# Neighbour attention: spreading undivided exponentials and dividing through one minus the mask

### What is the reference?

```python
out1 = conv2d(x, conv2_w, conv2_b, PAD)
mask = jax.nn.sigmoid(conv2d(x, mask_w, mask_b, PAD))
xm = x * mask
q = conv2d(xm, q_w, q_b, 0)
k, v = conv2d(pad_x, k_w, k_b, 0), conv2d(pad_x, v_w, v_b, 0)      # pad_x: xm with a margin of 1
sims = [jnp.sum(q * k[:, :, i:i + H, j:j + W], axis=1) for i in range(3) for j in range(3)]
attn = jax.nn.softmax(jnp.stack(sims, axis=-1), axis=-1)
out2 = sum(attn[..., n][:, None] * v[:, :, i:i + H, j:j + W] for n, (i, j) in taps)
return out1 * mask + (1.0 - mask) * out2
```

### What was edited?

The exponentials are split, turned and spread without the division. Their sum and its reciprocal are formed behind the split; the reciprocal (20 values for each of 84 partitions) is split, turned and spread by itself, and multiplied into one minus the mask; the summed values are multiplied by that product. As the value bias can no longer be added ahead of that product (it is not divided), GpSimd adds it to the residual map and takes it from the bias of `c2`: `vb * (1 - mask) = vb - vb * mask`. On ScalarE the copy of the turned exponentials goes ahead of the eviction of `c2`, and six products of zeros behind `c2` are dropped.

```diff
             conv3(PB, W["c2"], 0, XROWS, 1).then_inc(S["c2_mm"], 1)
-            idle(6, 6)
             pe.wait_ge(S["near_lo"], 1)
...
+            def inverse_turned():
+                pe.wait_ge(S["near_lo"], 2)
+                for r in range(NBLKS):
+                    mm = nc.tensor.transpose(psum[0:PIECES * 4, 0, :].bitcast(BF16)[:, r * NBLK:(r + 1) * NBLK],
+                                             inv3[:, r].rearrange("p a j -> p (a j)"), identb[0:NBLK, 0:NBLK])
+                mm.then_inc(S["nt_mm"], 1)
+            def inverse_spread():
+                pe.wait_ge(S["nt_ev"], 2)
+                nc.tensor.matmul(psum[:, 2, 0:XW], ones_sb[0:PIECES * 4, TAPS * 128:(TAPS + 1) * 128], inv_t[:, :],
+                                 start=True, stop=True).then_inc(S["bc_mm"], 1)
...
             for k, n in enumerate(V_ORDER):
+                if k == 1:
+                    inverse_turned()
                 for m in SPREADS_BEFORE[k]:
                     spread(m)
+                if k == 3:
+                    inverse_spread()
                 values_of(n)
```

VectorE:

```diff
             dve.wait_ge(S["near_exp"], 1)
+            nc.vector.tensor_copy(hi, near[:, :, :]).then_inc(S["near_split"], 1)
+            nc.vector.tensor_tensor(rest[:, :, :], near[:, :, :], hi, ALU.subtract).then_inc(S["near_split"], 1)
+            nc.vector.tensor_copy(mid, rest[:, :, :]).then_inc(S["near_split"], 1)
+            nc.vector.tensor_tensor(lo, rest[:, :, :], mid, ALU.subtract).then_inc(S["near_lo"], 1)
             nc.vector.tensor_reduce(sm, a, AX.X, ALU.add).then_inc(S["near_sum"], 1)
             nc.vector.reciprocal(rc, sm).then_inc(S["near_rec"], 1)
-            nc.vector.tensor_tensor(a, a, rc.unsqueeze(2).to_broadcast([NBLK, NBLKS * 4, TAPS]), ALU.mult
-                                    ).then_inc(S["near_split"], 1)
-            nc.vector.tensor_copy(hi, near[:, :, :]).then_inc(S["near_split"], 1)
-            nc.vector.tensor_tensor(rest[:, :, :], near[:, :, :], hi, ALU.subtract).then_inc(S["near_split"], 1)
-            nc.vector.tensor_copy(mid, rest[:, :, :]).then_inc(S["near_split"], 1)
-            nc.vector.tensor_tensor(lo, rest[:, :, :], mid, ALU.subtract).then_inc(S["near_lo"], 1)
+            nc.vector.tensor_copy(inv_hi, inv).then_inc(S["near_split"], 1)
+            nc.vector.tensor_tensor(inv_rest, inv, inv_hi, ALU.subtract).then_inc(S["near_split"], 1)
+            nc.vector.tensor_copy(inv_mid, inv_rest).then_inc(S["near_split"], 1)
+            nc.vector.tensor_tensor(inv_lo, inv_rest, inv_mid, ALU.subtract).then_inc(S["near_lo"], 1)
...
+            dve.wait_ge(S["bc_mm"], TAPS + 1)
+            dve.wait_ge(S["unmask"], 1)
+            nc.vector.tensor_tensor(inv_mask[:, :], psum[:, 2, 0:XW], unmask[:, :], ALU.mult).then_inc(S["inv_mask"], 1)
             dve.wait_ge(S["v_mm"], len(V_ORDER))
-                nc.vector.scalar_tensor_tensor(mixed[:, c], psum[:, 6, c], vcol("vb"), unmask[:, c], ALU.add, ALU.mult
+                nc.vector.tensor_tensor(mixed[:, c], psum[:, 6, c], inv_mask[:, c], ALU.mult
```

ScalarE and GpSimd:

```diff
-            act.wait_ge(S["c2_mm"], 1)
-            nc.scalar.activation(plain[:, :], psum[:, 1, 0:XW], ACT.Identity, bias=vcol("c2b")
-                                 ).then_inc(S["c2_act"], 1)
             act.wait_ge(S["nt_mm"], 1)
             nc.scalar.copy(near_t[:, :], psum[0:PIECES * 36, 2, :].bitcast(BF16)[:, 0:XW]).then_inc(S["nt_ev"], 1)
+            act.wait_ge(S["c2_mm"], 1)
+            nc.scalar.activation(plain[:, :], psum[:, 1, 0:XW], ACT.Identity, bias=V2[:, 11:12]
+                                 ).then_inc(S["c2_act"], 1)
+            act.wait_ge(S["nt_mm"], 2)
+            nc.scalar.copy(inv_t[:, :], psum[0:PIECES * 4, 0, :].bitcast(BF16)[:, 0:XW]).then_inc(S["nt_ev"], 1)
...
+            nc.gpsimd.tensor_tensor(V2[:, 11:12], vcol("c2b"), vcol("vb"), ALU.subtract).then_inc(S["scaled"], 1)
...
-                    nc.gpsimd.tensor_copy(inner(PC, r0, nr)[at:at + 32], src).then_inc(S["xr_copy"], 1)
+                    nc.gpsimd.tensor_scalar(inner(PC, r0, nr)[at:at + 32], src,
+                                            V[lanes, VCOL["vb"]:VCOL["vb"] + 1], None, ALU.add
+                                            ).then_inc(S["xr_copy"], 1)
```

More of the change, by code:

```diff
@@ L212, in program @@
         V = sb("vectors", [128, len(VEC)])
-        V2 = sb("scaled_vectors", [128, 11])
+        V2 = sb("scaled_vectors", [128, 12])
         tab_sb = sb("act_tables", [128, 3 * THR_SETS * 32], F16)
-        ones_sb = sb("tap_ones", [128, TAPS * 128], F16)
+        ones_sb = sb("tap_ones", [128, (TAPS + 1) * 128], F16)
         fix16 = sb("ident_and_copies_f16", [128, 2 * 128], F16)
@@ L303, in program @@
         near3 = sb("near_parts", [NBLK, NBLKS, PIECES, 4 * TAPS], BF16)
+        inv3 = sb("near_inverse_parts", [NBLK, NBLKS, PIECES, 4], BF16)
+        inv_t = sb("near_inverse_turned", [PIECES * 4, XW], BF16)
+        inv_mask = sb("inverse_times_unmask", [128, XW])
         near_t = sb("near_turned", [PIECES * 4 * TAPS, XW], BF16)
@@ L392, in program @@
             near_split    near_lo nt_mm nt_ev c2_mm c2_act plain_a plain_ready
-            bc_mm wv_ready pair_ready v_mm mixed
+            bc_mm inv_mask wv_ready pair_ready v_mm mixed
             h_mm xh_ready scr0 scr1 rep_in0 rep_in1 rep_mm rep_act rep_dve mask_set sign_set above a_mm t1_ready b_mm t3_ready c_mm f_ready
@@ L460, in _ @@
                     first = 1 if h == 0 else 0
-                    nc.gpsimd.tensor_copy(inner(PC, r0, nr)[at:at + 32],
-                                          src[:, first:first + nr, 1 + q:1 + q + SIDE - 1:2]).then_inc(S["xr_copy"], 1)
+                    lanes = slice(MAIN[h].start + 32 * p, MAIN[h].start + 32 * p + 32)
+                    nc.gpsimd.tensor_scalar(inner(PC, r0, nr)[at:at + 32],
+                                            src[:, first:first + nr, 1 + q:1 + q + SIDE - 1:2],
+                                            V[lanes, VCOL["vb"]:VCOL["vb"] + 1], None, ALU.add
+                                            ).then_inc(S["xr_copy"], 1)
             pool.wait_ge(S["xr_copy"], 8)
@@ L1219, in _ @@
             dve.wait_ge(S["near_exp"], 1)
+            nc.vector.tensor_copy(hi, near[:, :, :]).then_inc(S["near_split"], 1)
+            dve.wait_ge(S["near_split"], 1)
+            nc.vector.tensor_tensor(rest[:, :, :], near[:, :, :], hi, ALU.subtract).then_inc(S["near_split"], 1)
+            dve.wait_ge(S["near_split"], 2)
+            nc.vector.tensor_copy(mid, rest[:, :, :]).then_inc(S["near_split"], 1)
+            dve.wait_ge(S["near_split"], 3)
+            nc.vector.tensor_tensor(lo, rest[:, :, :], mid, ALU.subtract).then_inc(S["near_lo"], 1)
             nc.vector.tensor_reduce(sm, a, AX.X, ALU.add).then_inc(S["near_sum"], 1)
@@ L1223, in _ @@
             dve.wait_ge(S["near_rec"], 1)
-            nc.vector.tensor_tensor(a, a, rc.unsqueeze(2).to_broadcast([NBLK, NBLKS * 4, TAPS]), ALU.mult
-                                    ).then_inc(S["near_split"], 1)
-            dve.wait_ge(S["near_split"], 1)
-            nc.vector.tensor_copy(hi, near[:, :, :]).then_inc(S["near_split"], 1)
-            dve.wait_ge(S["near_split"], 2)
-            nc.vector.tensor_tensor(rest[:, :, :], near[:, :, :], hi, ALU.subtract).then_inc(S["near_split"], 1)
-            dve.wait_ge(S["near_split"], 3)
-            nc.vector.tensor_copy(mid, rest[:, :, :]).then_inc(S["near_split"], 1)
-            dve.wait_ge(S["near_split"], 4)
-            nc.vector.tensor_tensor(lo, rest[:, :, :], mid, ALU.subtract).then_inc(S["near_lo"], 1)
+            inv = rc.rearrange("p (n j) -> p n j", j=4)
+            inv_rest = rest[:, :, 0:4]
+            inv_hi, inv_mid, inv_lo = (inv3[:, :, n, :] for n in range(PIECES))
+            nc.vector.tensor_copy(inv_hi, inv).then_inc(S["near_split"], 1)
+            dve.wait_ge(S["near_split"], 4)
+            dve.wait_ge(S["near_lo"], 1)
+            nc.vector.tensor_tensor(inv_rest, inv, inv_hi, ALU.subtract).then_inc(S["near_split"], 1)
+            dve.wait_ge(S["near_split"], 5)
+            nc.vector.tensor_copy(inv_mid, inv_rest).then_inc(S["near_split"], 1)
+            dve.wait_ge(S["near_split"], 6)
+            nc.vector.tensor_tensor(inv_lo, inv_rest, inv_mid, ALU.subtract).then_inc(S["near_lo"], 1)
             for n, t in enumerate(TAP_ORDER):
@@ L1238, in _ @@
                 nc.vector.tensor_tensor(rows(weighted[:, n, :]), rows(spread_out), neighbour(t), ALU.mult).then_inc(S["wv_ready"], 1)
+            dve.wait_ge(S["bc_mm"], TAPS + 1)
+            dve.wait_ge(S["unmask"], 1)
+            nc.vector.tensor_tensor(inv_mask[:, :], psum[:, 2, 0:XW], unmask[:, :], ALU.mult).then_inc(S["inv_mask"], 1)
+            dve.wait_ge(S["inv_mask"], 1)
             dve.wait_ge(S["v_mm"], len(V_ORDER))
-            dve.wait_ge(S["unmask"], 1)
             for r0, nr in D_CHUNKS:
                 c = cols(r0, nr)
```

(16 more changed lines are left out.)

### What did one profiled run look like?

How to read it: one execution, slowest core, us unless ns; L and a number is a source line. 1 busy time by engine, 2 the same in 40 slices (tenths; PEclk the granted TensorE clock), 3 DMA queues, 4 the chain that set the end, 5 groups by cost and what they waited for, 6 DMA issues and landing times.

```text
span 148.7 us, 3357 instructions; the slowest of 8 cores (146.9 to 148.7 us)
## 1 busy us (share of the span) xinstructions
PE 128.0 (86%) x1398; PEld 68.5 (46%) x1398; DVE 89.2 (60%) x204; ACT 71.5 (48%) x143; POOL 33.6 (23%) x48
## 2 busy tenths in 40 slices
PE   5996798997959598999998779999898899778791
PEld 3553576664414344444438655333435466132250
DVE  5379923267751267686846532938565943797951
ACT  3537850155281759685835275712103605954400
POOL 8528600000000000000004301600582103970300
PEclk9999999999999999999999999999999999999999
DMA  5899810000000000000000000000000000164001
GB/s 124 223 284 315 289 38 4 0 4 4 0 0 4 0 0 0 0 0 0 4 0 4 0 4 0 0 0 4 0 0 0 2 4 0 50 115 109 4 0 54
DMA packets 4510, 6.13 MB, mean 41 GB/s; under 512 B 768, under 2 KB 3344, under 8 KB 4496
## 3 DMA queue, kind: packets, MB, share of 16 engines
q1 hardware_dynamic: 4320, 5.91, 14.1%
q10 hardware_dynamic: 176, 0.02, 0.1%
HBM read 5.52 MB, written 0.40 MB: 40 GB/s over the span
## 4 chain that ended last, share of the span: by engine, by line
PE 56%; DVE 24%; ACT 7%; issue 4%; DMA 4%; SPq 2%; POOL 1%; DVEq 0%; ACTq 0%
PE psum L698 22%; DVE reached L1268 4%; PE psum L516 4%; PE psum L522 3%; DVE near_products L1202 3%; PE psum L903 3%; PE psum L763 2%; DMA weighted<-scratch 2%; PE psum L636 2%; PE psum L528 2%; DMA qk_weights<-qk 2%; PE psum L852 2%; SPq L422 1%; POOL weighted L485 1%; DVE weighted L1238 1%
## 5 line engine op out<-in xcount | busy, mean ns | idle before, releaser
L698 PE MATMUL psum<-keys_and_wv_then_pairs,w_w 128*64 128x392 f32 (+4 forms) x144 | 25.6, 506 | 2.1 <-DVE keys_and_wv_then_pairs L1128 1.5
L698 PEld LDWEIGHTS psum<-keys_and_wv_then_pairs,w_w 128*64 128x64 f32 x144 | 11.6, 135 | 15.8 <-issue 12.9
L903 PE MATMUL psum<-reached,act_tables 128*32 128x392 f16 (+2 forms) x288 | 14.4, 308 | 3.3 <-DVE reached L1268 3.2
L461 POOL COPY map_c<-keys_and_wv_then_pairs 32x392 f32<-32x392 f32 (+1 forms) x8 | 3.0, 370 | 63.0 <-DVE keys_and_wv_then_pairs L1157 62.6
L528 PE MATMUL psum<-idle_zeros 128*128 128x256 bf16 x91 | 14.5, 296 | 1.0 <-DVE table_warmer L989 1.0
L698 PE MATMUL psum<-keys_and_wv_then_pairs,w_dw 128*64 128x336 f32 (+2 forms) x48 | 8.6, 506 | 2.9 <-DVE keys_and_wv_then_pairs L1121 1.8
L528 PEld LDWEIGHTS psum<-idle_zeros 128*128 128x128 bf16 x91 | 8.3, 105 | 5.7 <-issue 3.1
L903 PEld LDWEIGHTS psum<-reached,act_tables 128*32 128x32 f16 x288 | 5.7, 95 | 9.9 <-DVE reached L1268 5.9
L1507 ACT ACTIVATE argument<-psum,vectors 128x392 f16<-128x392 f32 (+2 forms) x6 | 3.0, 532 | 14.8 <-PE psum L873 8.5
L495 POOL TENSOR_SCALAR above_first_break<-argument 128x392 f16<-128x392 f16 (+2 forms) x6 | 7.0, 1185 | 12.7 <-ACT argument L1507 12.7
L1136 DVE TENSOR_SCALAR keys_and_wv_then_pairs<-psum,vectors 64x392 f32<-64x392 f32 (+5 forms) x15 | 8.2, 547 | 2.2 <-PE psum L698 2.1
(11 more groups left out here) (195 smaller groups left out, 235.3 us busy)
## 6 DMA issues: line engine op xcount, KB each, us to landing
weighted<-scratch SPq DMA_DIRECT2D x8, 98.0 KB, 3.0
w_l<-pack_l SPq DMA_DIRECT2D x1, 576.0 KB, 10.0
w_dw<-pack_dw SPq DMA_DIRECT2D x2, 256.0 KB, 8.6
w_gate<-pack_gate SPq DMA_DIRECT2D x1, 464.0 KB, 8.2
x_windows<-xw SPq DMA_DIRECT2D x2, 196.0 KB, 3.0
x_parity<-xp SPq DMA_DIRECT2D x1, 392.0 KB, 4.8
near_products<-xq SPq DMA_DIRECT2D x1, 392.0 KB, 7.1
w_w<-pack_w SPq DMA_DIRECT2D x2, 192.0 KB, 8.6
```

The lines of the kernel that those rows point to most:

```text
L698: mm = nc.tensor.matmul(psum[MAIN[h], bk, 0:n * SIDE], w[:, x, h, :], maps[h][:, span(h, first, n, entries), x:x + SIDE], start=(x == 0 an ...
L903: mm = nc.tensor.matmul(psum[32 * j:32 * j + 32, bk, 0:n], tab[:, coef, s, :], masks[:, u % 2, s, j, 0:n], start=(s == 0), stop=(coef == 0 ...
```

### What were the times without the change?

| | |
|---|---|
| time, median of 3 runs | 150.77 us (150.62 to 151.09) |
| profiled execution, its own time | 150.82 us |
| its span, slowest core (all cores) | 148.7 us (146.9 to 148.7) |
| busy TensorE / VectorE / ScalarE / GpSimd | 86% / 60% / 48% / 23% |
| granted clock of TensorE, by core | 0.998 to 1.0 |

### Did it help?

The edit saved 0.67% of the run time.

The kernel became faster. Its median is 150.3 us, that of the kernel before on the same chips 151.09 us; the ratio is 0.9933, with a 95% interval of 0.9912 to 0.9954. That is 1.0 us, with an interval of 0.7 to 1.3 us. Executions in which one die ran at a granted clock of 0.82 to 0.89 (one of the ten of the kernel after, at 165.19 us) are left out of every ratio here. The means of the others, 151.17 us before and 150.15 us after, lie 1.0 us apart, the medians 0.8 us.

A forecast was written before the change was run, and what follows sets the result against it. The prediction took one serial chain, from exponentials through VectorE's steps, turning and spreading to value products, to set the end. 0.9 - 0.2 - 0.25 gave about 0.45 to 0.5 us gained: 150.28 us, range 149.85 to 150.8.

The forecast's parts named there:

- the forecast gain, 0.45 to 0.5 us: Whole kernel: 0.9 us from the earlier turning, less 0.2 for the weighting's delay and 0.25 for TensorE's insertions.
- nothing else sets the end in this stage: Exponentials to value products: one serial chain, so what is taken off it should reach the kernel's end; no separate size.
- 1.06 us of VectorE's work goes, of which 0.9 us count: Ahead of the turning: sum, reciprocal and division go, 1.06 us; TensorE's plain convolution until 103.32 leaves 0.9 us.
- sum, reciprocal and four small steps of VectorE then delay the first weighting by 0.2 us: Before weighting: VectorE ends some 0.2 us after the first spread lands, so the weighting gains 0.7 us.
- TensorE's insertions give 0.25 us back: Fifth spread to value products: the reciprocal's five turnings (0.44 us) and spread (0.23 to 0.35 us) lose an estimated 0.25 us.
- the three terms: Sum for the whole change: 0.9 us at the turning, minus 0.2 at the weighting, minus 0.25 for TensorE's insertions.

### Why was the prediction right in direction and too low in size?

**The main cause.** The kernel is faster because VectorE's sum, reciprocal and division left the one serial chain between the exponentials and the first spread. In the traces the turning of the exponentials starts 1.97 us behind them in place of 2.95, and the stage from the exponentials to the next layer's first argument takes 11.60 us in place of 12.41, the same on all 8 cores within 0.02 us. That is 0.81 us of the 1.0 us (0.7 to 1.3) that the timed runs show. With the sum and the reciprocal put back ahead of the split, and only the division left out, the stage took 12.22 us; with the two changes of order alone, on the kernel before, 12.43 us. The time forecast, 150.28 us, met the measured 150.3 so closely by luck: the kernel before measured 151.09 us this time and not 150.77, and the forecast gain, 0.45 to 0.5 us, was only half of the timed 1.0 us.

**That nothing else sets the end in this stage, so that what is taken off its chain reaches the end: held, as far as the traces follow it.** From the next layer's first argument to the last layer's last argument both kernels took 14.72 to 14.73 us, so the 0.81 us arrive there whole. The two profiled spans, 148.7 and 148.6 us, hide the gain, because the last layer's trip of its arguments through memory took 7.45 us in the execution profiled after the change and 6.63 in the one before; that the gain reaches the end is shown by the timed runs.

**That 1.06 us of VectorE's work goes, of which 0.9 us count, since TensorE is still in the plain convolution: held, a little low.** The turning gained 0.98 us. The convolution was charged to the end of its last product (3.03 us from its first start); the first turning started 2.96 us after that start, 0.07 us ahead of that end. The price of the pieces: the sum and the reciprocal 0.61 us, the division the remaining 0.37.

**That sum, reciprocal and four small steps of VectorE then delay the first weighting by 0.2 us: failed.** The four small steps, which split the reciprocal, were priced by the 0.27 us of the 20-column reciprocal. The casts and subtractions of 20 columns took 0.17 to 0.18 us each; VectorE was through 3.24 us behind the exponentials and then waited 0.24 us for the first spread. The weighting gained the whole 0.98 us, not 0.7. The trace of the kernel before had a better price: VectorE's copies of 32 to 56 columns took 0.19 us. Such a step is mostly a fixed part, as an f32 subtraction of 180 columns took 343 ns and one of 20 columns 176 ns. The Trainium skill (VectorE: DVE Perf Modes, section on the TRN2 errata) gives (N + 151) / 0.96 ns for an f32 `tensor_tensor` addition of N = 512 or 2048 columns; worked out for 180 and 20 columns that is an estimate of 345 and 178 ns. The trace agrees, with its 343 and 176 ns.

**That TensorE's insertions give 0.25 us back: right in kind, too high.** Without the turning, copy, spread and product of the reciprocal the stage took 11.45 us, so they cost 0.15 us. With the three terms as measured the sum is 0.98 - 0 - 0.15 = 0.83 us, against 0.81 measured in the stage. TensorE has become the one that sets the stage: from the fifth spread to the last value product the chain of waits runs through its instructions alone.

**What the prediction didn't say.** It treated the dropped zeros and ScalarE's new order as given, and both had to come with the division for the gain to arrive. With the six products of zeros put back the turning stood behind them until 2.64 us and the stage took 12.24 us: 0.63 of the 0.81 us gone. The Trainium skill (PSUM — Partial Sum Buffer, section "Engine vs sequencer instructions") states that matmuls start in program order; the trace agrees, as the turning was ready 0.79 us before it started. With the eviction of the plain convolution again ahead of the copy on ScalarE the stage took 12.12 us, 0.52 us more: about 0.14 us for the order itself, and 0.38 us because GpSimd's product of the evicted map then ran beside a VectorE cast and the cast took 1.05 us in place of 0.17. On the kernel before, both changes together moved the stage by 0.02 us, since VectorE came last there.

**What stays open.** The timed gain, 1.0 us (0.7 to 1.3), holds the 0.81 us of the stage; whether the remaining 0.2 us is real isn't settled. The kernel before with the order alone changed also timed 0.35 us faster (0.06 to 0.65) with its stage unchanged, and without the turning and spread of the reciprocal the kernel timed 1.5 us faster than before (1.0 to 2.0) with 0.96 us in the stage. The last layer's trip through memory varied by more than these differences, from 5.9 to 8.0 us over the cores of all traces; what sets it was not tested.

### What carries over to other kernels?

A division by a sum over a short axis can be taken off a serial chain: pass the undivided values on, and multiply the reciprocal in at a point that has to wait anyway. When the step that came last goes, find the one behind it in each engine's order; work that cost nothing where it stood (six products of zeros, an eviction) can take most of the gain. Price a short instruction by one of its own kind and length, not by the nearest name in the profile.

### What did the runs show of the hardware that had not been expected?

A VectorE cast of 20 columns, f32 to bf16, between tiles in SBUF, took 1.05 us in place of 0.17 when it began 0.05 us after a GpSimd `tensor_tensor` of 1.07 us; both ended within 0.03 us of each other, and with GpSimd's product started later the cast took 0.17 us again. The Trainium skill (SBUF — State Buffer, section "Who interferes with whom") states that casts may enter a mode that takes the port pair which VectorE shares with GpSimd, and that who comes second is blocked for the other's whole instruction. The trace agrees with that order and length. Weightings that read one operand from PSUM took 0.58 to 0.60 us beside the same GpSimd product, and 0.58 us where GpSimd idled.

GpSimd's eight copies into the residual map became additions of a bias held one value to a partition. For 32 partitions and 392 columns one took 1.30 us in place of 0.54, for 28 columns 0.35 in place of 0.20, and the eight 6.6 us in place of 3.0. It cost nothing here: GpSimd still idled 4.3 us ahead of its next work.
